# A bidirectional GRU: its inputs in two fp16 parts instead of three bf16 ones, and its reset gate computed ahead of its update gate

**Profile.** One profiled execution on the slowest core, in us unless ns is written; L12 is line 12 of the kernel. 1 busy time (PEld: TensorE's weight loads), 2 busy tenths in 40 slices (PEclk: granted clock), 3 DMA queues, 4 the chain that ended last, 5 costly groups with the idle time before them and its releaser, 6 DMA issues. The chain is left out here.

```text
span 3214.3 us, 126718 instructions
## 1 busy us (share of the span) xinstructions
PE 3002.3 (93%) x50228; PEld 2287.5 (71%) x50228; DVE 2526.3 (79%) x12073; ACT 1753.0 (55%) x5562; POOL 1056.6 (33%) x2518
## 2 busy tenths in 40 slices
PE   6799999999957989999999999999999999789987
PEld 2366665666513339999999999999999999455654
DVE  5699999999854767878777778888888888598772
ACT  2599999999803144444444444444444444344443
POOL 2378787787600012222222222222222222000000
PEclk9899999999968985555555555555555555689999
DMA  2223233233230000000000000000000000000000
GB/s 63 94 92 117 92 116 117 92 117 117 62 89 20 3 9 4 4 4 4 4 4 4 4 4 4 4 4 4 4 4 4 4 4 4 1 1 1 1 6 15
DMA packets 48216, 104.72 MB, mean 33 GB/s; under 512 B 11305, under 2 KB 18793, under 8 KB 47692
## 3 DMA queue, kind: packets, MB, share of 16 engines
q1 hardware_dynamic: 32796, 45.53, 5.0%
q0 software_dynamic: 13824, 50.34, 4.3%
q10 hardware_dynamic: 1072, 1.60, 0.2%
HBM read 84.06 MB, written 13.37 MB: 30 GB/s over the span
## 5 line engine op out<-in xcount | busy, mean ns | idle before, releaser
L556 PE MATMUL g_zr<-g_hp,g_wp 97*128 97x4 f16 x24576 | 1075.1, 171 | 3.1 <-DVE g_hp L606 3.1
L556 PEld LDWEIGHTS g_zr<-g_hp,g_wp 97*128 97x128 f16 x24576 | 949.5, 108 | 83.9 <-DVE g_hp L606 4.6
L644 ACT ACTIVATE g_e<-g_n 96x8 f32<-96x8 f32 x2048 | 357.7, 175 | 561.2 <-DVE g_n L593 561.2
L606 DVE TENSOR_TENSOR_SCAN g_hp<-g_gates,g_e 96x16 f16<-96x16 f32 x2048 | 383.7, 187 | 266.2 <-ACT g_e L644 180.6
L534 PE MATMUL g_zr<-s_inner,g_wi 96*128 96x64 bf16 (+1 forms) x6144 | 571.2, 234 | 3.2 <-DVE g_hs L583 3.2
L641 ACT ACTIVATE g_gates<-g_zr 96x16 f32<-96x16 f32 x2048 | 401.6, 196 | 237.5 <-PE g_zr L556 236.1
L563 PE MATMUL g_n<-g_hp,g_wp 97*128 97x8 f16 x8192 | 520.2, 174 | 0.0
L914 DVE CUSTOM_DVE_ANT_0 a_negated<-a_scores,a_mask 128x1024 f32<-128x1024 f32 x384 | 468.3, 1220 | 59.1 <-PE a_scores L832 57.7
L940 ACT ACTIVATE a_probs<-a_negated,a_negmax 128x1024 f32<-128x1024 f32 x384 | 442.4, 1152 | 18.3 <-DVE a_negmax L914 8.7
L593 DVE TENSOR_TENSOR_SCAN g_n<-g_gates,g_n 96x24 f32<-96x24 f32 x2048 | 424.3, 207 | 7.7 <-ACT g_gates L641 7.7
L862 PEld LDWEIGHTS a_turned<-a_ident,a_probs 128*128 128x128 f32 x3072 | 357.8, 141 | 93.6 <-ACT a_probs L940 3.5
(11 more groups left out here) (310 smaller groups left out, 3480.1 us busy)
## 6 DMA issues: line engine op xcount, KB each, us to landing
a_mask<-in_L_mask POOLq DMA_DIRECT2D x96, 512.0 KB, 5.4
a_k<-k_rows SPq DMA_DIRECT2D x96, 144.0 KB
a_q<-q_rows SPq DMA_DIRECT2D x96, 72.0 KB
o_parts<-a_o_sb SPq DMA_DIRECT2D x384, 18.0 KB
o_part<-o_parts SPq DMA_DIRECT2D x32, 192.0 KB
q_rows<-r_parts SPq DMA_DIRECT2D x12, 192.0 KB
k_rows<-r_parts SPq DMA_DIRECT2D x4, 576.0 KB, 3.6
out_x<-x SPq DMA_DIRECT2D x4, 384.0 KB, 3.0
```

What stands on the lines that cost most here:

```text
L556: mm = pe.matmul(zr_bank[u, k][:, 1 - g, d, :, at], wp[0:97, part, (2 * u + d) * NG + g, :], hp[u][0:97, d * NB:(d + 1) * NB, e], start=False,
L606: ve.tensor_tensor_scan(flat(hp[u][0:C]), keep, flat(e1[u][:, :, :]), 0.0, ALU.mult, ALU.subtract).then_inc(h1_ok[u], 1)
L644: act.activation(e1[u][:, :, 0], tn[u, k][:, :, 2], ACT.Tanh, scale=to_tanh).then_inc(n_and_zh[u], 1)
```

**Starting point.**

| | before |
|---|---|
| time, median of 3 runs (range) | 3214.84 us (3214.58 to 3222.49) |
| profiled execution, its own time | 3216.37 us |
| its span | 3214.3 us |
| busy in the span | TensorE 93%, VectorE 79%, ScalarE 55%, GpSimd 33% |
| the layer's input projection and split | about 1171 to 1198 us |
| the first chunk's 144 input products | 1199.3 to 1206.2 us |
| the 1,024 steps | 1206.2 to about 2755 us, 1.51 us each |

**Reference program.**

```python
def _gru_dir(x, wih, whh, bih, bhh, reverse):
    gx = jnp.einsum('blc,gc->blg', x, wih) + bih
    def step(hprev, gxt):
        gh = hprev @ whh.T + bhh
        r = jax.nn.sigmoid(gxt[:, :h] + gh[:, :h])
        z = jax.nn.sigmoid(gxt[:, h:2 * h] + gh[:, h:2 * h])
        n = jnp.tanh(gxt[:, 2 * h:] + r * gh[:, 2 * h:])
        hn = (1.0 - z) * n + z * hprev
        return (hn, hn)
    _, ys = jax.lax.scan(step, h0, jnp.swapaxes(gx, 0, 1))
...
```

**Patch.** The inputs of the recurrence and their weights are split into two fp16 parts instead of three bf16 ones, so that three products (`PRODUCTS`) stand for one fp32 product instead of six. The inputs are scaled by a power of two on the way. That scale, and a common one for the weights, comes from bounds that `down_and_gates` works out with more small operations (left out of the diff here).

In a step the reset gate's high products come first, then up to three input products (`FILL`), then its low products; the update gate's high products, the candidate's, and the update gate's low products follow. The reset gate and the update gate each have their own sigmoid. The gates' banks in PSUM are laid out anew (a pair's update gate lies in the other pair's candidate bank, and the candidate scan's result in the reset gate's bank), and TensorE waits, ahead of the update gate's products, for the other pair's candidate scan, and ahead of the candidate's products for the other pair's update sigmoid.

```diff
@@ -335,9 +335,11 @@
 SCANS = ('f_fw', 'b_rv', 'b_fw', 'f_rv')
 NG = 3
 T = 16
+FILL = 3
 NC = L // T
 GC = 2 * NB
-PRODUCTS = ((0, 0), (0, 1), (1, 0), (1, 1), (0, 2), (2, 0))
+PRODUCTS = ((0, 0), (0, 1), (1, 0))
+REACH = 9.85
 GATE_ROWS = (C, C + 2)
@@ -348,8 +350,8 @@
     sb = lambda n, shape, dt=F: ctx.enter_context(nc.sbuf_tensor("g_" + n, shape, dt, side="right"))
     return dict(w_out=sb("w_out", [C, 2, C]), w_in=sb("w_in", [C, 4 * C]),
-                wi=sb("wi", [C + 2, 2, 3, ND * NG, 128], BF), wp=sb("wp", [C + 1, 2, ND * NG, 128], H16),
-                unscale=sb("unscale", [C, 2]))
+                wi=sb("wi", [C + 2, 2, 2, ND * NG, 128], H16), wp=sb("wp", [C + 1, 2, ND * NG, 128], H16),
+                unscale=sb("unscale", [C, 2]), of_x=sb("of_x", [C + 2, 1], mybir.dt.int32))
 def gate_loads(nc, ctx, d, gates):
...
             add(1)
             ve.wait_ge(high, 1)
             ve.tensor_tensor(wp[:, 1, :, 0:C], whole, wp[:, 0, :, 0:C], ALU.subtract)
+            add(2)
             for k in range(2):
                 ve.wait_ge(part0, k + 1)
-                ve.tensor_tensor(rests[k][:, :, :], wih[k][:, :, :], wi[0:K[k], k, 0, :, 0:C],
-                                 ALU.subtract).then_inc(rest0, 1)
-            add(2)
-            for k in range(2):
-                ve.wait_ge(part1, k + 1)
-                ve.tensor_tensor(wi[0:K[k], k, 2, :, 0:C], rests[k][:, :, :], wi[0:K[k], k, 1, :, 0:C], ALU.subtract)
+                ve.tensor_tensor(wi[0:K[k], k, 1, :, 0:C], wih[k][:, :, :], wi[0:K[k], k, 0, :, 0:C], ALU.subtract)
             add(3)
...
@@ -503,16 +545,18 @@
         e1 = [sb(f"e1{u}", [C, GC, 2]) for u in range(2)]
         hs = [sb(f"hs{u}", [C, 2, GC, 2]) for u in range(2)]
-        zr_bank = {(u, k): c.enter_context(nc.psum_tensor(f"g_zr{u}{k}", [128, 2, 2, NB, 2 * T], F))
-                   for u in range(2) for k in range(2)}
+        r_bank = {(u, k): c.enter_context(nc.psum_tensor(f"g_r{u}{k}", [128, 4, 2 * NB, T], F))
+                  for u in range(2) for k in range(2)}
         n_bank = {(u, k): c.enter_context(nc.psum_tensor(f"g_n{u}{k}", [128, 4, 2 * NB, T], F))
                   for u in range(2) for k in range(2)}
-        tn = {uk: t[0:C, 3].rearrange("p c t -> p (c t)")[:, 0:GC * 3].rearrange("p (c e) -> p c e", e=3)
-              for uk, t in n_bank.items()}
+        tn = {uk: t[0:C, 1].rearrange("p c t -> p (c t)")[:, 0:GC * 3].rearrange("p (c e) -> p c e", e=3)
+              for uk, t in r_bank.items()}
+        reset = {(u, k): r_bank[u, k][:, 0] for u in range(2) for k in range(2)}
+        update = {(u, k): n_bank[1 - u, k][:, 3] for u in range(2) for k in range(2)}
         init, seen = sem("init"), sem("seen")
         pair = lambda n: [sem(f"{n}{u}") for u in range(2)]
-        h1_ok, h2_ok, zr_mm, n_and_gates, pre, n_and_zh, h_ok, y_ok = map(
-            pair, ("h1", "h2", "zr_mm", "n_and_gates", "pre", "n_and_zh", "h", "y"))
+        h1_ok, h2_ok, r_mm, z_mm, n_and_reset, pre, n_and_zh, h_ok, y_and_update = map(
+            pair, ("h1", "h2", "r_mm", "z_mm", "n_and_reset", "pre", "n_and_zh", "h", "y_and_update"))
         block = c.enter_context(nc.Block())
         flat = lambda t: t.rearrange("p c e -> p (c e)")
         n_terms = {uk: t[:, 0:3].rearrange("p a c t -> p (a c) t").rearrange("p (c e) t -> p c e t", e=3)
@@ -526,11 +570,11 @@
                 u, K, (px, pw) = d // 2, (96, 98)[half], PRODUCTS[i]
                 at = T + chunk * T if u == 0 else L - chunk * T
-                o = n_terms[u, k][:, (d % 2) * NB:(d % 2 + 1) * NB, 2, :] if g == 2 else \
-                    zr_bank[u, k][:, 1 - g, d % 2, :, 0:T]
+                own = slice((d % 2) * NB, (d % 2 + 1) * NB)
+                o = n_terms[u, k][:, own, 2, :] if g == 2 else (reset, update)[g][u, k][:, own, :]
                 x = inner[0:K, half, px, :, at:at + T]
-                first = d % 2 == 0 and half == 0 and g != 1 and i == 0
+                first = (d == 0 or (d == 2 and g == 0)) and half == 0 and i == 0
                 pe.matmul(o, wi[0:K, half, pw, d * NG + g, :], x, start=first, stop=False, skip_group_check=True)
@@ -548,28 +592,38 @@
                     at = column(u, t)
-                    for e, ok, parts in ((1, h1_ok, 2), (0, h2_ok, 1)):
-                        pe.wait_ge(ok[u], s + 1)
-                        for g in range(2):
-                            for d in range(2):
-                                for part in range(parts):
-                                    mm = pe.matmul(zr_bank[u, k][:, 1 - g, d, :, at],
-                                                   wp[0:97, part, (2 * u + d) * NG + g, :],
-                                                   hp[u][0:97, d * NB:(d + 1) * NB, e], start=False,
-                                                   stop=(e == 0), skip_group_check=True)
-                    mm.then_inc(zr_mm[u], 1)
+                    q = 2 * t + u
+                    share = items[q * len(items) // (2 * T):(q + 1) * len(items) // (2 * T)] if chunk + 1 < NC else []
+                    early = FILL if q else 0
+
+                    def gate(bank, g, e, parts):
+                        for d in range(2):
+                            for part in range(parts):
+                                mm = pe.matmul(bank[:, d * NB:(d + 1) * NB, at],
+                                               wp[0:97, part, (2 * u + d) * NG + g, :],
+                                               hp[u][0:97, d * NB:(d + 1) * NB, e], start=False,
+                                               stop=(e == 0), skip_group_check=True)
+                        return mm
+
+                    pe.wait_ge(h1_ok[u], s + 1)
+                    gate(reset[u, k], 0, 1, 2)
+                    projections(pe, chunk + 1, share[:early])
+                    pe.wait_ge(h2_ok[u], s + 1)
+                    gate(reset[u, k], 0, 0, 1).then_inc(r_mm[u], 1)
+                    if s + u:
+                        pe.wait_ge(pre[1 - u], s + u)
+                    gate(update[u, k], 1, 1, 2)
+                    if s + u:
+                        pe.wait_ge(y_and_update[1 - u], 2 * (s + u))
                     for d in range(2):
                         for part in range(2):
                             mm = pe.matmul(n_terms[u, k][:, d * NB:(d + 1) * NB, 0:2, at],
                                            wp[0:97, part, (2 * u + d) * NG + 2, :],
                                            hp[u][0:97, d * NB:(d + 1) * NB, :],
                                            start=False, stop=(part == 1), skip_group_check=True)
-                    mm.then_inc(n_and_gates[u], 1)
-
-                    q = 2 * t + u
-                    if chunk + 1 < NC:
-                        projections(pe, chunk + 1,
-                                    items[q * len(items) // (2 * T):(q + 1) * len(items) // (2 * T)])
+                    mm.then_inc(n_and_reset[u], 1)
+                    gate(update[u, k], 1, 0, 1).then_inc(z_mm[u], 1)
+                    projections(pe, chunk + 1, share[early:])
         @block.vector
         def _(ve):
@@ -585,17 +639,17 @@
             for u in range(2):
                 ve.sem_inc(h1_ok[u], 1)
                 ve.sem_inc(h2_ok[u], 1)
-                ve.sem_inc(y_ok[u], 1)
+                ve.sem_inc(y_and_update[u], 1)
             def before_n(u, k, t, s):
-                ve.wait_ge(n_and_gates[u], 2 * s + 2)
+                ve.wait_ge(n_and_reset[u], 2 * s + 2)
                 ve.tensor_tensor_scan(flat(tn[u, k]), flat(gates[u][:, :, 0:6:2]),
                                       flat(n_terms[u, k][0:C, :, :, column(u, t)]),
                                       0.0, ALU.mult, ALU.add).then_inc(pre[u], 1)
             def z_times_h(u, t, s):
-                ve.wait_ge(y_ok[u], s + 1)
+                ve.wait_ge(y_and_update[u], 2 * s + 2)
                 ve.scalar_tensor_tensor(e1[u][:, :, 1], gates[u][:, :, 3], -1.0, hs[u][:, 1 - t % 2, :, 1],
                                         ALU.add, ALU.mult).then_inc(n_and_zh[u], 1)
@@ -636,10 +690,13 @@
                 chunk, t = divmod(s, T)
                 k = chunk % 2
                 for u in range(2):
-                    zr = zr_bank[u, k][0:C, :, :, :, column(u, t)].rearrange("p g d b -> p g (d b)")
-                    act.wait_ge(zr_mm[u], s + 1)
-                    act.activation(gates[u][:, :, 3:5].rearrange("p c g -> p g c"), zr, ACT.Sigmoid,
-                                   scale=to_gate).then_inc(n_and_gates[u], 1)
+                    at = column(u, t)
+                    act.wait_ge(r_mm[u], s + 1)
+                    act.activation(gates[u][:, :, 4], reset[u, k][0:C, :, at], ACT.Sigmoid,
+                                   scale=to_gate).then_inc(n_and_reset[u], 1)
+                    act.wait_ge(z_mm[u], s + 1)
+                    act.activation(gates[u][:, :, 3], update[u, k][0:C, :, at], ACT.Sigmoid,
```

(107 more changed lines are left out.)

56 lines of the change are left out of this document (36 added, 20 removed).

**Forecast.** The prediction took each 1.51 us step to be bound by a chain of waits, not by TensorE. Savings of 26 us in the steps, 3.5 and about 1 ahead gave 3214.8 - 30 = 3185 us, range 3148 to 3226.

**Outcome.** Run time went up by 0.61%.

| | before | after |
|---|---|---|
| time, median (range) | 3214.71 us (3213.92 to 3222.49) | 3235.22 us (3234.68 to 3236.89) |
| ratio to before, 95% interval | | 1.0061 [1.0047, 1.0074] |
| span of the profiled execution | 3214.3 us | 3233.5 us |
| start of the fp32 input projection | 1157.78 us | 1161.57 us |
| first split of the inputs by VectorE | 1171.30 us | 1181.90 us |

The kernel became slower by 0.6%. Of the 19.2 us between the two spans, 1562.9 - 1549.7 = 13.2 us lie in the 1,024 steps, and 1213.4 - 1206.9 = 6.5 us ahead of the first one; what follows the steps is 0.5 us shorter.

What follows compares the result with a forecast made beforehand.

Steps and rivals of the forecast that it cites:

- an earlier reset gate: In each step, the reset gate's sigmoid starts about 0.055 us earlier and is about 0.02 us shorter; 0.025 us a step counted.
- 4.5 us ahead of them: Ahead of the first step, 3.5 us from halving the first chunk's projections and about 1 us from splitting the inputs.
- the vector engine's fixed order: In each step, pair 1's candidate scan stands behind the second pair's low part, so starts at best 0.04 us earlier, not 0.06.
- a near tie of the update gate: In each step, its product with the old state ends just ahead of the tanh, so only 0.025 us is counted.
- The strongest way to the other side: In the steps, second sigmoid and new waits add 0.045 us each, 46 us in all, giving 3256 us; slower had chance 0.20.
- the second sigmoid standing before the tanh: In ScalarE's order within a step, one of two causes together adding 0.045 us a step; slower had chance 0.20.
- the new waits pushing the update gate onto the loop: TensorE's waits on the other pair, one of two causes together adding 0.045 us a step; slower had chance 0.20.
- Half the input products: Ahead of the first step, the first chunk's 144 projections become 72, taking 3.5 us instead of 6.9; no gain counted in steps.
- The split of the inputs: Ahead of the steps, held by its fp32 matmuls, so it gains only about 1 us at its end.

**Why the prediction was wrong.**

The forecast was 30 us faster: 26 us from an earlier reset gate in the 1,024 steps, 4.5 us ahead of them. Measured were 20 us slower: 13.2 us more in the steps, 6.5 us more ahead of them.

**Main cause: TensorE's new wait on the other pair.** The change puts a pair's update gate in the PSUM bank that holds the other pair's candidate terms, and so TensorE has to wait for the other pair's candidate scan before it may write there. In the changed kernel pair 1's reset products started at 1502.12 us, and the products behind them at 1502.24, after pair 0's scan ended at 1502.18. That is a gap of 0.12 us where pair 0, whose wait is over by then, has 0.08, and everything of pair 1 that follows is late by the difference. With TensorE's two waits on the other pair taken away, in the same order of products and with both sigmoids, a step took 1.466 us instead of 1.526, and the 1,024 steps 1501.4 us instead of 1562.9. So the waits cost 0.060 us a step, 61 us in all, and take back more than the 48 us that the step without them gains on the kernel before (1549.7). Of the 0.060 us, 0.04 is the gap seen in the timeline; the rest is not placed. (That run put the update gate in an idle bank and left out the later input products; the changed kernel's last 16 steps, which have no input products either, take 1.527 us.) The Trainium skill, PSUM — Partial Sum Buffer, in the section PSUM bank collisions raise a hardware error, says that PSUM has to be guarded by bank and quadrant of partitions, not by address. No run here shows a collision; what the runs show is the price of the guard.

**The step that failed.** The prediction said that the vector engine's fixed order would let through 0.04 us a step, and took off a little for a near tie of the update gate. The limit was right: without the waits the step was 1.466 us, 0.047 below the 1.513 of before, and its timeline follows that order, with the update gate 0.01 us ahead of the tanh. But the forecast gave the new waits no time at all in its likeliest case, and they cost 0.060 us a step. It followed pair 0, whose update products come after the other pair's scan, and didn't lay pair 1's products beside pair 0's scan: before the change that scan ran from 1502.27 to 1502.48 us, while pair 1's gate products ran from 1502.16 to 1502.65:

```profile
1502.16 0.49 PE L556 MATMUL g_zr<-g_hp,g_wp 97*128 97x4 f16 x12
```

The 0.025 us it counted as a gain became a loss of 0.013.

**The strongest way to the other side**, as the prediction saw it, had two causes: the second sigmoid standing before the tanh, and the new waits pushing the update gate onto the loop, together 0.045 us more a step than before. The waits were it, at 0.013 us more than before. The second sigmoid alone was not: leaving it out altogether brought the steps from 1562.9 to 1555.4 us only. The same wait also held pair 1's candidate, whose scan stayed 0.24 us behind pair 0's new state.

**Order and wait together.** With the candidate's products issued ahead of the update gate's, and the wait moved behind them, the step fell to 1.496 us and the kernel was 0.4% faster than before the change (ratio 0.9959). With the same order and the wait left in front a step took 1.555 us, and the kernel was 1.5% slower than before (1.0152). The two differ only in the place of that one wait, 0.059 us a step. So it isn't the place of the candidate alone; the wait has to come when the scan is already over. With the wait moved and all work in, every other step took 1.47 us, as without any wait; in the ones between, by the timeline, the second wait, for the other pair's update sigmoid, still held the candidate's products.

**Half the input products.** The forecast gave the fewer products in the steps nothing, and that was right: with the two fp16 parts alone and the old step, the steps took 1549.4 us against 1549.7. Ahead of the first step, the first chunk's products fell from 6.94 to 3.79 us: 3.15 saved, 3.5 forecast.

**The split of the inputs** was forecast to gain 1 us, as being held by its fp32 matmuls. From the start of the input projection to the first step's preparation it took 46.44 us (1161.57 to 1208.01), against 40.46 before (1157.78 to 1198.24): 6.0 us more. Already before the change it was VectorE that held the matmuls there, and GpSimd that held VectorE:

```profile
1162.15 7.25 POOL L1406 MEMSET s_inner<- 2x8448 bf16 x1
1162.24 7.45 DVE L1640 TENSOR_SCALAR l_w<-l_w 128x96 f32<-128x96 f32 x3
...
1172.57 23.55 PE L1384 MATMUL s_in_product<-s_z,g_w_in 96*96 96x512 f32 x48 [4.43 <-DVE s_y L1414]
```

GpSimd clears the rows of one part fewer in the change, but its new scaling of two rows took 11.01 us and held two VectorE operations for 10.97 us, behind which the first split stood. With that scaling left out the split came 9.78 us after the projection's start, against 20.33 in the changed kernel and 13.52 before the change. So the two parts in themselves gain there, and the scaling takes more than that back.

The input projection itself started 3.8 us later. The stage that scales the weights, with more small operations one behind the other, took 24.83 us instead of 24.08, which is 0.75 us of it. The other 3.04 us were there when this stage, the first with an edited instruction, began (1101.68 us against 1098.64). In the seven profiles of kernels with the change's code up to there it began between 1097.24 and 1101.68 us, so those 3 us aren't shown to come from the change.

**What to carry to other kernels.**

When two chains share an engine and a change lays their data into one PSUM bank, lay the writer's slot beside the other chain's reader in the old timeline: a wait is free only if that read is over before the writer gets there, and for a pair of chains it has to be looked up for each of the two. Issue first what needs no wait, and put the guarded products behind it. A short operation on few partitions isn't cheap on GpSimd if a vector operation on the critical path stands beside it.

**What the runs showed of the hardware.**

A GpSimd operation on 2 partitions x 4,224 elements took 11.01 us, and two VectorE operations of 96x96 elements in SBUF beside it, which take 0.44 us without it, lasted 10.97 us: they ended when GpSimd's did. Beside a GpSimd memset of 3.73 us three such operations of 128x96 elements lasted 3.95 us, and three more after it 0.61. VectorE's scans of 128x32 elements beside a GpSimd memset of 3.61 us weren't held (0.19 to 0.21 us each). The Trainium skill, GPSIMD Engine Reference, section 1 Specifications, says that GpSimd shares its SBUF interfaces with VectorE, and that VectorE instructions contend with it in a 2-port perf mode or with two SBUF inputs. The trace agrees that some are held and others not; but the scans have two SBUF inputs and were not held beside that memset. In which mode the held operations ran, no run here shows.

TensorE's granted clock was 0.50, its lower level (1.2 GHz), from 1215 to 2700 us in every kernel here: in the change, where the engine is busy for 1481.6 of these 1485 us, and without the waits, where it is busy for 1371.9.
